# Rows handed on from expert to expert, rows as the stationary side of the up product, and more expert weights on chip

## What was changed

Both expert stages now go expert by expert into one sum. The tokens that an expert shares with the next are found in groups of four inside the pipeline; a product hands its finished rows on to the next expert, for every expert, and its shared slots go to one of two sets of rows aside. Adds go alternately under two semaphores, so two are in flight, each waiting for the one before the last. The up product has the 128 gathered rows stationary and streams the 352 columns of w1 and w3; its result lies with rows on partitions, so hidden is turned by TensorE and copied by ScalarE ahead of the down product. In the first layer 20 experts' weights have a place on chip, 8 in tiles of their own and 12 in the four tiles of attention that hold stacked queries and keys, and in the second layer 24; they are loaded in routing, two experts a chunk from the fifth chunk on. The zeroing of the second sum, its load, addition and store in attention are gone; attention's masks are placed near the end of the first expert stage; its set-up on VectorE goes in five pieces between experts. The loops are written out instead of looped.

```diff
+GROUP = 4
+EXPERT_WORDS = DC * SI + 2 * D
+OWN_SLOTS = 24
...
-def open_handover(nc, ctx, tag, arrivals, layer):
+def open_handover(nc, ctx, tag, arrivals, layer, lent=()):
...
+    own = LANES if lent else OWN_SLOTS
+    to.weights_loaded, to.first_load = arrivals.weights_loaded, layer * E
+    to.w13 = [ctx.enter_context(nc.sbuf_tensor(f"{tag}_w13_{s}", [P, DC, SI], F32))[:] for s in range(own)]
+    to.w2 = [ctx.enter_context(nc.sbuf_tensor(f"{tag}_w2_{s}", [IH, 2, D], F32))[:] for s in range(own)]
+    for tile in lent:
+        words = tile[:].rearrange("p h t -> p (h t)").bitcast(F32)
+        for at in range(0, H * T // 2 - EXPERT_WORDS + 1, EXPERT_WORDS):
+            to.w13.append(words[:, at:at + DC * SI].rearrange("p (c s) -> p c s", c=DC))
+            to.w2.append(words[0:IH, at + DC * SI:at + EXPERT_WORDS].rearrange("p (g d) -> p g d", g=2))
...
+def load_expert(eng, dram, to, e):
+
+    s, lane = e % len(to.w13), e % LANES
+    wait_count(eng, to.weights_loaded[lane], 32 * ((to.first_load + e) // LANES))
+    eng.dma_start(to.w13[s], dram.w13[e]).then_inc(to.weights_loaded[lane], 16)
+    eng.dma_start(to.w2[s], dram.w2[e]).then_inc(to.weights_loaded[lane], 16)
...
-                    if odd is not None:
-                        sp.dma_start(odd[c], w.blank[:, 0:D].unsqueeze(1).to_broadcast([P, NT, D])
-                                     ).then_inc(odd_zeroed, 16)
-                    if 0 <= c - WEIGHTS_FROM < LANES:
-                        load_expert(sp, dram, to, c - WEIGHTS_FROM, c - WEIGHTS_FROM)
+                    for e in range(2 * (c - WEIGHTS_FROM), min(2 * (c - WEIGHTS_FROM) + 2, len(to.w13))):
+                        if e >= 0:
+                            load_expert(sp, dram, to, e)
...
+                def add(e):
+                    to_rows = slot_to[:, e:e + 1] if e < E - 1 else w.slot_token[:, e:e + 1]
                     nc.gpsimd.indirect_dma_start(
-                        out=accs[e % len(accs)], out_offset=bass.IndirectOffsetOnAxis(
-                            ap=to_rows.bitcast(U32), axis=0),
-                        in_=y[s][:], in_offset=None, compute_op=ALU.add).then_inc(added[e % len(accs)], 16)
-
-                pool.sem_inc(y_free, LANES)
...
+                for e in range(E):
                     pool.wait_ge(y_scaled, e + 1)
                     if e + LANES < E:
-                        gather(e + LANES, e % LANES)
-                    wait_count(pool, added[e % len(accs)], 16 * (e // len(accs)))
-                    add(e, e % LANES)
-                    if e >= len(accs):
-                        pool.sem_inc(y_free, 1)
-                for n in range(len(accs)):
-                    pool.wait_ge(added[n], 16 * E // len(accs))
+                        gather(e + LANES)
+                    wait_count(pool, added[e % 2], 16 * (e // 2))
+                    if e % GROUP == 0:
+                        pool.wait_ge(redirected, e // GROUP + 1)
+                    add(e)
+                for n in range(2):
+                    pool.wait_ge(added[n], 16 * E // 2)
 
             @block.scalar
             def _(act):
-                def silus(i):
...
+                def silus(e):
+
+                    wait_count(act, hidden_ready, e - 1)
+                    act.wait_ge(up_ready, e + 1)
+                    nc.scalar.activation(silu[e % 2][:], p_up[e % 2][:, 0:I], ACT.Silu).then_inc(silu_ready, 1)
+
+                def bring_hidden(e):
+                    act.wait_ge(hidden_turned, e + 1)
+                    nc.scalar.copy(hiddenT[e % 2][:], p_hidden[:]).then_inc(hiddenT_ready, 1)
 
                 silus(0)
-                with act.Fori(1, E // 2) as i:
-                    silus(i)
+                for e in range(E):
+                    if e + 1 < E:
+                        silus(e + 1)
+                    bring_hidden(e)
...
+                def scale(e):
 
                     dve.wait_ge(y_ready, e + 1)
-                    dve.wait_ge(y_free, e + 1)
-                    ins = nc.vector.tensor_scalar(y[s][:], p_y[s % 2][:], got[s][:, bass.ds(e + D, 1)], 0.5,
-                                                  ALU.mult, ALU.mult)
-                    if in_pairs and s % 2:
+                    wait_count(dve, added[e % 2], 16 * (e // 2 - LANES // 2 + 1))
+                    ins = nc.vector.tensor_scalar(y[e % LANES][:], p_y[e % 2][:], got[e % LANES][:, e + D:e + D + 1],
+                                                  0.5, ALU.mult, ALU.mult)
+                    if e:
                         dve.drain()
-                        ins = nc.vector.tensor_tensor(y[s][:], y[s][:], p_join[:], ALU.add)
+                        ins = nc.vector.tensor_tensor(y[e % LANES][:], y[e % LANES][:], p_join[:], ALU.add)
                     ins.then_inc(y_scaled, 1)
 
-                def find_pairs():
-
-                    nc.vector.tensor_copy(token[:], w.slot_token[:]).then_inc(tokens_ready, 1)
+                def tokens():
+
+                    nc.vector.tensor_copy(token[:], w.slot_token[:])
                     dve.drain()
-                    for n in range(E // LANES):
-                        some = slice(4 * n, 4 * n + 4)
-                        dve.wait_ge(tokens_spread, n + 1)
-                        nc.vector.tensor_tensor(
-                            same[:, some, :], p_up[n % 2][:],
-                            token[:, LANES * n:LANES * n + LANES:2].unsqueeze(2).to_broadcast([P, 4, P]),
-                            ALU.is_equal).then_inc(spread_read, 1)
-                        dve.drain()
-                        nc.vector.tensor_reduce(shared_with[:, some], same[:, some, :], AX.X, ALU.add)
-                    nc.vector.tensor_scalar(aside[:], token[:, 0:E:2], -1.0, w.dummy_row[:, 0:1], ALU.mult, ALU.add)
+                    for n in range(2):
+                        ins = nc.vector.tensor_scalar(aside[:, n:E:2], token[:, n:E:2], -1.0, w.aside_row[:, n:n + 1],
+                                                      ALU.mult, ALU.add)
+                    ins.then_inc(tokens_ready, 1)
+
+                def find_shared(g):
+
+                    n = group_size(g)
+                    some = slice(GROUP * g, GROUP * g + n)
+                    dve.wait_ge(tokens_spread, g + 1)
+                    nc.vector.tensor_tensor(same[g % 2][:, 0:n, :], p_tokens[:, 0:n, :],
+                                            token[:, some].unsqueeze(2).to_broadcast([P, n, P]),
+                                            ALU.is_equal).then_inc(spread_read, 1)
                     dve.drain()
-                    nc.vector.tensor_tensor(aside[:], aside[:], shared_with[:], ALU.mult)
+                    nc.vector.tensor_reduce(handed_on[g % 2][:, 0:n], same[g % 2][:, 0:n, :], AX.X, ALU.add)
                     dve.drain()
-                    nc.vector.tensor_tensor(slot_to[:], aside[:], token[:, 0:E:2], ALU.add).then_inc(redirected, 1)
-
-                if pre:
-                    set_up_attention(nc, dve, w, pre)
-                if in_pairs:
-                    find_pairs()
-                    pipeline_written(bring, multiply, scale)
-                else:
-                    pipeline(dve, bring, multiply, scale)
+                    nc.vector.tensor_tensor(moved[g % 2][:, 0:n], aside[:, some], handed_on[g % 2][:, 0:n], ALU.mult)
+                    dve.drain()
+                    nc.vector.tensor_tensor(slot_to[:, some], moved[g % 2][:, 0:n], token[:, some],
+                                            ALU.add).then_inc(redirected, 1)
+
+                tokens()
+                bring(0)
+                find_shared(0)
+                bring(1)
+                multiply(0)
+                for e in range(E + 1):
+                    if e + 2 < E:
+                        bring(e + 2)
+                    if e + 1 < E:
+                        multiply(e + 1)
+                    if e:
+                        scale(e - 1)
+                    if e % GROUP == 2 and e // GROUP + 1 < E // GROUP:
+                        find_shared(e // GROUP + 1)
+                    if pre and e % GROUP == 0 and 3 <= e // GROUP < 8:
+                        set_up_attention(nc, dve, w, pre, e // GROUP - 3)
...
+                def up(e):
+                    wait_expert_weights(pe, to, e)
                     pe.wait_ge(xT_ready, e + 1)
-                    for g in range(4):
-                        for h in range(DC):
-                            ins = nc.tensor.matmul(p_up[s % 2][0:IH, g, :], w13[s][:, h, g * IH:(g + 1) * IH],
-                                                   xT[s % 2][:, h, :], start=(h == 0), stop=(h == DC - 1))
+                    for h in range(DC):
+                        ins = nc.tensor.matmul(p_up[e % 2][:, 0:SI], xT[e % 2][:, h, :], w13[e % slots][:, h, :],
+                                               start=(h == 0), stop=(h == DC - 1))
                     ins.then_inc(up_ready, 1)
 
-                def down(e, q, s):
```

(202 more changed lines are left out.)

88 lines of the change are left out of this document (26 added, 62 removed).

## What the kernel has to compute

```python
def ffn(xf):                                  # 8192 tokens, D = 256
    scores = softmax(xf @ gate_w.T)           # E = 64 experts
    _, idx = top_k(scores + gate_b, 6)        # K = 6 experts a token
    # each expert keeps its first CAP = 128 tokens, in the order of the tokens
    xb = zeros((E, CAP, D)).at[se, pos].set(xf[tok], mode='drop')
    h = silu(einsum('ecd,eid->eci', xb, w1)) * einsum('ecd,eid->eci', xb, w3)   # I = 176
    yb = einsum('eci,edi->ecd', h, w2)
    y = zeros_like(xf).at[tok].add(contrib * wf[:, None])   # weighted rows added at their tokens
    z = (silu(xf @ ws1.T) * (xf @ ws3.T)) @ ws2.T           # shared expert
    return y + z

x = x + 0.5 * ffn(layernorm(x))
x = x + attention(layernorm(x))               # 16 heads of 16, latent k and v, rotary, masked by pages of 64
x = x + 0.5 * ffn(layernorm(x))
```

## Where the time went without the edit

| | before |
|---|---|
| median of three executions | 2036.9 us |
| the profiled execution, its span | 2036.17 us, 2034.4 us |
| PE busy (matmuls) | 1796.7 us, 88% |
| PEld, DVE, ACT, POOL busy | 1157.8, 1274.6, 1071.4, 873.6 us |
| HBM read, written | 136.17 MB, 80.38 MB |
| granted TensorE clock, mean | 0.957 of full speed |

### Its profile

The page is one execution under the profiler, slowest core; times in us unless marked ns, Lnnn a source line. Parts: engine busy times, 40 slices in busy tenths (PEclk is TensorE's granted clock), DMA queues, the critical chain, the costliest instruction groups (busy, mean ns, idle before and its releaser), DMA issues. The chain is left out here.

```text
span 2034.4 us, 33948 instructions
## 1 busy us (share of the span) xinstructions
PE 1796.7 (88%) x11458; PEld 1157.8 (57%) x11458; DVE 1274.6 (63%) x3131; ACT 1071.4 (53%) x2132; POOL 873.6 (43%) x938
## 2 busy tenths in 40 slices
PE   5999997999926799999999999999699999888886
PEld 2566564888813344445545445454356656678786
DVE  4778786444336577777777777773477878744333
ACT  3777664111114577777777777777377766401110
POOL 1011010688736666556655566640101101146675
PEclk9999999999967899999999999999799999989998
DMA  2435442999843344444444444331232433269886
GB/s 86 132 100 164 133 130 103 245 260 260 208 110 94 104 116 116 116 118 125 125 124 119 132 119 116 95 85 43 77 101 79 134 109 103 75 163 227 224 219 120
DMA packets 218389, 270.03 MB, mean 133 GB/s; under 512 B 18394, under 2 KB 185466, under 8 KB 218238
## 3 DMA queue, kind: packets, MB, share of 16 engines
q1 hardware_dynamic: 193662, 230.33, 37.4%
q0 software_dynamic: 24576, 37.77, 9.9%
HBM read 136.17 MB, written 80.38 MB: 106 GB/s over the span
## 5 line engine op out<-in xcount | busy, mean ns | idle before, releaser
L1340 DVE TENSOR_REDUCE a_smax<-a_p_ring 128x1 f32<-128x512 f32 (+2 forms) x768 | 353.8, 505 | 153.7 <-PE a_p_ring L1427 148.6
L1242 ACT ACTIVATE a_probs<-a_p_ring 128x512 f32<-128x512 f32 x640 | 363.9, 606 | 104.2 <-PE a_p_ring L1439 102.6
L1427 PE MATMUL a_p_ring<-p_ks,p_qs 100*128 100x512 bf16 (+3 forms) x1024 | 247.4, 306 | 46.0 <-ACT a_probs L1242 20.6
L634 ACT ACTIVATE e_silu<-e_p_up 88x256 f32<-88x256 f32 x128 | 48.7, 380 | 424.6 <-PE e_p_up L703 328.9
L47 POOL TENSOR_TENSOR f_rstd<-f_mv,eps 128x4 f32<-128x4 f32 x32 | 25.6, 800 | 557.1 <-DVE f_mv L41 552.6
L703 PE MATMUL e_p_up<-e_xT,h_w 128*88 128x128 f32 x2048 | 255.5, 280 | 0.8 <-DVE e_xT L644 0.8
L1439 PE MATMUL a_p_ring<-p_qs,p_ks 103*128 103x512 bf16 (+3 forms) x1024 | 244.2, 305 | 7.0 <-ACT a_probs L1242 6.7
L703 PEld LDWEIGHTS e_p_up<-e_xT,h_w 128*88 128x88 f32 x2048 | 240.4, 163 | 1.3 <-issue 1.1
L455 PE MATMUL f_p_up<-f_xnT,f_ws1T 128*128 128x512 f32 x384 | 188.0, 612 | 1.5 <-ACT f_xnT L250 1.5
L586 POOL DMA_INDIRECT e_got<-rows,slot_token x128 | 127.3, 995 | 140.5 <-issue 134.0
L496 PE MATMUL f_p_z<-f_ws2T,f_hidden 128*128 128x256 f32 (+1 forms) x768 | 184.6, 391 | 1.9 <-DVE f_hidden L343 1.9
(11 more groups left out here) (154 smaller groups left out, 3297.6 us busy)
## 6 DMA issues: line engine op xcount, KB each, us to landing
h_w<-w_in SPq DMA_DIRECT2D x128, 352.0 KB
p_qs<-a_parts SPq DMA_DIRECT2D x192, 128.0 KB, 2.5
p_ks<-a_parts SPq DMA_DIRECT2D x192, 128.0 KB, 2.5
h_w<-w_in SPq DMA_DIRECT2D x128, 176.0 KB
rows<-f_row SPq DMA_DIRECT2D x32, 640.0 KB, 6.8
h_x<-x_in SPq DMA_DIRECT2D x16, 512.0 KB, 5.9
acc<-h_x SPq DMA_DIRECT2D x16, 512.0 KB, 2.8
acc<-blank SPq DMA_DIRECT2D x16, 512.0 KB, 4.1
```

The lines of the kernel that those rows point to most:

```text
L1242: nc.scalar.activation(to[:], p_score[s][:], ACT.Exp, scale=SCALE).then_inc(score_free[s], 1)
L1340: ins = nc.vector.tensor_reduce(smax[:, t, 4 * g + h:4 * g + h + 1], p_score[s][:, at:at + length], AX.X, ALU.max)
L1427: ins = nc.tensor.matmul(p_score[s][:, at:at + length], qs[1 - u][0:SR + MASK, 4 * g + h, t * P:(t + 1) * P], ks[1 - u][0:SR + MASK, 4 * g ...
```

## Expected

POOL, DMA and paired adds bound the expert stages before, PE at 3.4 us an expert after. First expert stage +11, second -30, attention -6, routing about 0: about -25 us, giving 2011 us, from 1982 to 2036.

## On the chip

Faster: a run takes 3.0% less time than it did.

The changed kernel takes 1975.07 us (median of four executions, 1972.46 to 1976.25) against 2036.16 us (four of the kernel before). The ratio is 0.9703, 95% interval 0.9678 to 0.9727: 61 us faster, and faster than the low end of the predicted range.

The account below looks back on a forecast made before the run.

Parts of the forecast that it names:

- what PE needs for an expert: Both expert stages after the change: PE needs 3.3 us an expert, 3.4 us with small gaps, above POOL's 3.1 us.
- the allowance: Both expert stages: small gaps raise PE's time for an expert from 3.3 to 3.4 us.
- 19 us more: First expert stage: 0.3 us x 64 slower, before taking off about 7 us at the end.
- 13 us less: Second expert stage: 0.2 us x 64 faster (-13), one part of that stage's -30 us.
- The forecast of +11 us for the first expert stage: First expert stage: 0.3 us x 64 slower, less about 7 us since POOL no longer lags at the end.
- the pair search: Start of the second expert stage: the search holding the first up product until 1787.2 us goes, -9 us.
- The limits: Expert stages before: DMA busy 0.98 and POOL about 3.1 us in the first, paired adds about 3.6 us in the second.
- Weights on chip: Moving 6 to 8 MB from each expert stage into routing stops DMA being a bound, but gains little against PE.
- Attention: Loses a load, a store and a POOL addition of each batch; PE busy 530 of 560 us: -6 us with its start.
- The ends of the stages: First expert stage: about 7 us less, POOL no longer lagging at the end; second: shorter tail of adds, -8 us.
- Routing: Routing stages, bound by PE: dropping the zero stores is worth about 0, the additional loads cost 0 to 2 us.

## Review

### Why the prediction had the direction right and the size too small

The prediction was 2011 us, 25 us less; the change gave 61 us.

**Main cause: the second layer's adds no longer go in pairs one after another, and a cheaper up product lets PE use the time.** Before, the second expert stage had two adds at a time, each pair waiting until the last had landed; PE stood idle 12.5 of 100 us and the stage took 264.3 us. With two alternating adds in flight it takes 221.4 us. With the paired order of adds and gathers put back alone it takes 252.4 us and the kernel 2011.7 us, so that order holds 31.0 of the stage's 42.9 us. With the old up product put back alone (weights stationary) the kernel takes 2012.1 us: without the cheaper product the rest of the change is worth about 23 us. The trace divides the 42.9 us also by time: 6.8 us to the first up product, since the search for shared rows went into the pipeline, 31.4 us from there to the last matmul (232.8 to 201.3 us), 4.7 us behind it. These divisions overlap and are not to be added.

**The step that failed: what PE needs for an expert.** The prediction started from 2.85 us before, replaced 1.75 us of the up product by 1.2, and added 0.2 for turning hidden, 0.43 for the join and 0.2 for spreading the tokens. That is 3.13 us, but it carried on with 3.3 and, for gaps, 3.4 us. Measured are 3.145 us with no gap. These terms were right, the sum and the allowance were not, and 0.25 us x 64 x 2 is 32 us. Measured from the first up product to the last matmul, the first expert stage went from 201.8 to 203.3 us where 19 us more were expected, and the second from 232.8 to 201.3 us where 13 us less were expected: 36 us together, the whole miss. The forecast of +11 us for the first expert stage (its terms, 19 less 7, make 12) went with it: it got 1.9 us shorter, as 3.145 us of PE there replace 3.12 us of POOL (16 gathers and 16 adds in 50 us). The rows gave no ground for an allowance: in the last windows of the first stage before, PE had been busy 19.84 of 20 us as soon as nothing else held it. That the other misses cancel is luck: attention and the first stage's start gained 8.5 and 3.2 us more than expected, the ends of the stages and the pair search 10 and 2 us less.

**The limits were named rightly.** That PE set the pace of neither stage before is shown by the kernel before with only its up product changed to rows stationary: PE was busy 83 and 84 of 100 us in the two stages, and the kernel took 2032.6 us, 0.2% less. That POOL paced the first stage is read from its rows alone. That PE sets the pace after the change is shown by the old up product in the changed kernel: 3.48 us an expert, PE busy 100 of 100 us, 2012.1 us. The part that is worth nothing alone is worth 37 us beside the others, because a join for every expert and the spreading of tokens fill PE.

**Weights on chip: rightly discounted, and even less than argued.** The prediction held that DMA would stop being a bound and that this gains little. With eight experts' places instead of 20 and 24 the kernel took 1977.7 us, within the measurement's uncertainty of the changed one, and from the first up product to the last matmul its stages were as long as with them. A DMA share of 0.98 did not hold PE up: 0.98 and 0.64 went with the same 5.1 matmuls a us.

**Attention: 14.5 us, not 6.** The prediction looked at the stretch where PE is busy 530 of 560 us, and there the change is worth 2.3 us. The rest came before the first result is stored, where the batches do not yet overlap and PE is busy only 122 of 171 us. With the second sum's load, addition and store put back alone that stretch went from 170.7 to 182.6 us, as against 182.9 before, and attention as a whole from 842.9 to 852.7. In the three other kernels without them, the stretch took 167.7, 169.6 and 171.2 us. The other 4.7 us is not explained by it; in those three kernels, whose attention is as the change has it, the whole stage took 841.3, 844.7 and 846.7 us, so part of it lies within what varies from run to run.

**The ends of the stages: 15 us expected, 5 came.** The prediction took 7 and 8 us off the time in which POOL finishes its adds. From the last matmul on, the first stage took 13.0 us before and 12.7 us after, the second 14.4 and 9.7. POOL needs about 3.1 us an expert in the changed kernel too, so it is hardly ahead of PE, and each of the last adds waits for the one before the last. With the slower up product put back, 3.48 us of PE an expert, the ends took only 10.0 and 5.6 us. In the first layer the masks of attention are placed at the same time; whether that delays the adds was not tried, and why the end there took 17.4 us with eight experts' places is open.

**Routing: 0, as forecast, but for another reason.** Dropping the zero stores was called worthless since PE is the bound. The first routing stage took 346.5 us with the zero stores and eight experts' weights, 346.4 without the stores and with eight, 347.1 without them and with twenty, and 353.3 with them and twenty, its statistics waiting 21.6 instead of 10.5 us for x. The stores dropped made room for the loads added, which, as the kernel with eight experts' places shows, were not needed.

Two rules of the Trainium skill bear on the adds. "DMA: Bandwidth & Descriptors", section Rules for kernel authors, says that an accumulating DMA reads its destination and writes later, and that another write in between is lost, so the earlier one's semaphore has to be waited for. No run here overlaps adds on shared rows; the kernel keeps to it with two adds in flight by handing the shared rows on. "Perfetto Trace Analysis", section DMA Instruction — SWDGE (GPSIMD), says that the end shown for such an instruction is that of the writing of its descriptors, not of the transfer. The trace agrees: POOL's record of an add is 1.59 us, and with the pairs put back the chain shows 4.95 us from about the start of the second add until it has landed.

### What to carry to other kernels

When a stage runs under several limits that lie close together (here 3.12 us of POOL, 3.6 us of a chain of adds, 2.85 us of PE), one part alone may give nothing, and the same part may be worth 37 us once another limit is gone: price each limit for the kernel as it will be, add the terms up, and take an allowance for gaps only where rows show gaps. A serial chain through a DMA's landing is broken by making its pieces independent, even at the price of more matmuls, as long as PE then needs less than the chain did (with the old up product it needed 3.48 us against 3.6, and the stage still fell from 264.3 to 239.9 us). Look at the first iterations of a pipelined stage on their own: work that its steady state hides stands in full on the path there.

### What the runs showed of the hardware

- DMA engines busy 0.98, at 262 GB/s, did not make a gap on TensorE: in two windows of 80 us, one with a share of 0.98 and one with 0.64, PE did 408 and 406 matmuls.
- A float32 matmul instruction with 352 columns takes 0.30 us in a row of four (1.19 us), against 0.22 us with 256 columns and 0.11 us with 128: time goes by the columns that are streamed, 0.85 ns each at the full granted clock, and not by the weight loads (16 loads of 88 columns went into the 1.75 us of the old up product). A single record shows 0.46 us for 352 columns, since the records of matmuls in a row overlap. Of the kernel before:

```profile
1930.73 1.75 PE e_p_up L703 x16
1932.48 0.87 PE e_p_y L710 x4
```

- The granted clock, as a mean over a window (of the levels 1.2 and 2.4 GHz, 0.50 and 1.00), was 0.96 and 0.95 of full speed in the second expert stage before, where PE was busy 70.5 of 80 and 87.5 of 100 us; 0.96 and 0.98 with the paired adds put back, where it was busy 70.8 of 80 and 92.6 of 100; and 1.00 where it had no gap. Gaps alone did not always lower it: it was 1.00 from 450 to 500 us of the kernel before, with PE busy 45.8 of 50 us.
- Stores of 8.4 MB (8192 x 256 x 4 bytes) cost the first routing stage 0.1 us beside the loads of eight experts' weights (346.5 against 346.4 us) and 6.3 us beside those of twenty (353.3 against 347.1), though the DMA share there was only about 0.5: 0.52 from 200 to 300 us and 0.49 from 300 to 340 us with both.
